# A four-layer graph network on one core: the last attention layer's order rewritten, and spare matmuls at waits

## The chip, the core and the metric

The kernel runs on one core of a Trainium2 chip. A core has five engines that run in parallel, each through its own queue of instructions in order: TensorE (PE, matmuls and transposes), VectorE (DVE), ScalarE (ACT), GpSimd (POOL) and SyncE (SP, which here issues every DMA). They share an on-chip memory, SBUF; PE writes its results into PSUM, from which DVE and ACT read. Engines wait for each other by semaphores. An instruction that waits holds up everything behind it on its engine. The metric is the device time of one execution in microseconds. TensorE's clock has two levels here, 1.2 and 2.4 GHz; the profile prints the granted clock as a share of the upper one.

## What is computed

`x` is 8 batches of 1024 nodes with 128 features, `adj` a 1024x1024 graph. Four graph layers follow one another, each with a residual and a layernorm. The change is in the last one (and adds a few matmuls ahead of it):

```python
def _L3_gnn_ref(h, adj_matrix, W, a):
    Wh = jnp.einsum('bnf,fo->bno', h, W)
    a1, a2 = (a[:Fout, 0], a[Fout:, 0])
    s1 = Wh @ a1
    s2 = Wh @ a2
    e = s1[:, :, None] + s2[:, None, :]
    e = jnp.where(e >= 0, e, ALPHA * e)
    e = jnp.where(adj_matrix[None] == 0, -jnp.inf, e)
    attention = jax.nn.softmax(e, axis=-1)
    return jnp.einsum('bij,bjo->bio', attention, Wh)

x = _layernorm(x + _L0_gnn_ref(...), axis=-1)
x = _layernorm(x + _L1_gnn_ref(...), axis=-1)
x = _layernorm(x + _L2_gnn_ref(...), axis=-1)
x = _layernorm(x + _L3_gnn_ref(x, adj, ...), axis=-1)
```

## The kernel before

The last layer (tag `l3`, semaphores `A3`) works through 8 batches. A batch is cut into 8 row tiles of 128 rows by 1024 columns. Each engine has a function that runs steps r = 0 to 7 for a batch, and its order is written out by hand in the code: there is no scheduler. Batches 1 to 6 run in a loop of two batches, the others are written out. Work on one tile t goes like this:

- DVE, the mask (line 578): T = scores from PSUM plus the mask G, with the row minimum into `small`. It reads one operand from PSUM and one from SBUF.
- POOL, U (line 854): U = 0.2 T + column, and for each pair of tiles the row minimum is made into `negmax` by one tensor_tensor (line 846) and two small tensor_scalars (line 851).
- DVE, W (line 584): T = min(T + column, U), two operands from SBUF.
- ACT, the exponential (line 465), with its row sum.
- PE transposes the tile in eight blocks into psT (line 310), ACT copies them to PT in two halves (line 495), and PE multiplies them with the values hN into psO (line 329). A product there is 128 by 512: it needs all four tiles of a half batch. Each shows as two records in the trace, since it is in fp32.
- For each half batch: ACT copies psO to OT (line 506), PE transposes it back into psB (line 370), DVE scales by 1/rowsum and adds the residual x in one operation (line 609, four of 128x128), then statistics (615, 619), ACT takes ln and exp (453, 456), DVE refines the result with five small operations (664 to 672), POOL normalises (line 864, four of 128x128), and SP writes the half out.

Beside this PE prepares the next batch: transposes of x (line 383), the values and score columns (line 336), and the scores broadcast over rows (line 352), which the next batch's first mask waits for. In the table of positions, `Y_AT`, `LN_EXP_AT`, `REFINE_AT` and `NORM_AT` say at which steps the half batches' parts stand: DVE's residual at r = 3 and 6, the refinement and POOL's normalisation at r = 5 and 7.

T has four tile buffers, U two, psT two halves, psB one. Ahead of the last layer, PE waits at three places that the change touches: at the start for the first inputs (line 397), before layer 1's second matrix product (line 921, after its batchnorm), and before layer 2 (line 933, after the second batchnorm).

## Time and profile before

| | us |
|---|---|
| median of 3 runs | 833.87 (833.19 to 835.13) |
| the profiled execution's own time | 833.68 |
| its span, first to last instruction | 831.9 |
| PE busy | 747.3 (90%) |
| DVE busy | 622.3 (75%) |
| ACT busy | 547.1 (66%) |
| POOL busy | 257.2 (31%) |

The span is what the trace covers; 1.8 us of the execution lie around it. Busy shares are averages over four layers with different limits. The last layer begins at about 564 us and takes the last 268 us; only there has POOL much to do. In the rows below a number in brackets is the idle time of the engine ahead of an instruction, with what ended it.

### The profile page before, as it was taken

The numbers are of one execution on the slowest core, as the hardware profiler recorded it, in microseconds if no ns is written. First come the engines' busy times: TensorE is split into PE (matmuls) and PEld (weight loads), VectorE is DVE, ScalarE is ACT, GpSimd is POOL, SyncE is SP. The second block draws the span as 40 slices with busy tenths as digits, with TensorE's granted clock in tenths as the row PEclk, the third lists the DMA queues.
The fourth block names the chain that finished last, engine by engine and source line by source line (L and its number), as shares of the span: only waits on it lengthen the run. The fifth ranks groups of instructions, "written<-read, shape, count | busy, mean of one in ns | idle before, by whom it ended". The sixth has DMA issues, their size and how long they took to land.

```text
span 831.9 us, 12623 instructions
## 1 busy us (share of the span) xinstructions
PE 747.3 (90%) x3370; PEld 507.7 (61%) x3370; DVE 622.3 (75%) x1630; ACT 547.1 (66%) x1147; POOL 257.2 (31%) x385
## 2 busy tenths in 40 slices
PE   5899999999999999997958899996798898889874
PEld 2666666766666658885425577585665565556542
DVE  2777787877769865776778786538798898898973
ACT  6977686776867765665818724712786786777661
POOL 0110000000000000002015622824567767867761
PEclk9999999999999999998978999999799999999998
DMA  8431011020000000000000000100001011100000
GB/s 311 179 126 51 2 51 32 18 76 0 0 0 0 1 1 0 0 1 0 0 0 1 1 0 1 51 26 0 2 25 52 27 38 38 50 13 13 25 26 25
DMA packets 22967, 26.35 MB, mean 32 GB/s; under 512 B 1168, under 2 KB 18832, under 8 KB 22928
## 3 DMA queue, kind: packets, MB, share of 16 engines
q1 hardware_dynamic: 22928, 25.90, 9.2%
q8 instruction: 16, 0.26, 0.1%
q14 instruction: 23, 0.19, 0.1%
HBM read 17.50 MB, written 4.19 MB: 26 GB/s over the span
## 4 chain that ended last, share of the span: by engine, by line
PE 23%; DVE 20%; issue 10%; ACT 5%; POOL 5%; DVEq 0%; POOLq 0%; ACTq 0%
PE psS L892 7%; PE psS L975 5%; DVE arena L578 4%; DVE arena L584 4%; PE psS L921 4%; DVE arena L609 2%; ACT H L1077 2%; PE psO L329 2%; DVE stats L615 2%; POOL arena L864 1%; POOL small L846 1%; POOL arena L854 1%; ACT arena L1079 1%; PE psT L902 1%; POOL negmax L851 1%
## 5 line engine op out<-in xcount | busy, mean ns | idle before, releaser
L329 PE MATMUL psO<-arena 128*128 128x512 f32 x512 | 240.9, 597 | 0.8 <-ACT arena L506 0.8
L495 ACT COPY arena<-psT 128x512 f32<-128x512 f32 x256 | 137.9, 591 | 88.2 <-PE psT L310 87.4
L465 ACT ACTIVATE arena<-arena,negmax 128x1024 f32<-128x1024 f32 x128 | 148.6, 1161 | 44.5 <-POOL negmax L851 37.9
L310 PE MATMUL psT<-ident,arena 128*128 128x128 f32 x1024 | 137.4, 278 | 36.8 <-ACT arena L465 26.0
L310 PEld LDWEIGHTS psT<-ident,arena 128*128 128x128 f32 x1024 | 117.1, 142 | 69.7 <-issue 43.1
L329 PEld LDWEIGHTS psO<-arena 128*128 128x128 f32 x512 | 88.6, 191 | 68.7 <-issue 68.6
L584 DVE SCALAR_TENSOR_TENSOR arena<-arena 128x1024 f32<-128x1024 f32 x64 | 89.3, 1395 | 10.9 <-POOL arena L854 10.9
L773 POOL TENSOR_SCALAR negmax<-rowmax 128x1 f32<-128x1 f32 x64 | 12.4, 194 | 266.1 <-DVE rowmax L570 266.1
L564 DVE SCALAR_TENSOR_TENSOR arena<-psS,G 128x1024 f32<-128x1024 f32 x64 | 77.8, 1216 | 20.4 <-PE psS L277 19.7
L854 POOL TENSOR_SCALAR arena<-arena 128x1024 f32<-128x1024 f32 x64 | 79.1, 1238 | 40.2 <-DVE small L578 40.2
L570 DVE CUSTOM_DVE_ANT_0 arena<-psS,arena 128x1024 f32<-128x1024 f32 x64 | 78.4, 1224 | 11.2 <-DVE arena L564 8.6
L578 DVE CUSTOM_DVE_ANT_0 arena<-psS,G 128x1024 f32<-128x1024 f32 x64 | 77.6, 1212 | 7.5 <-PE psS L352 2.6
L275 PE MATMUL psS<-FR 128*128 128x512 f32 x128 | 66.7, 521 | 0.4 <-DVE rowmax L570 0.4
L975 PE MATMUL psS<-H,AT 128*128 128x512 f32 x256 | 63.3, 393 | 2.9 <-issue 1.6
L892 PE MATMUL psS<-AT,FR 128*128 128x512 f32 x256 | 59.4, 390 | 0.0
L975 PEld LDWEIGHTS psS<-H,AT 128*128 128x128 f32 x256 | 47.3, 188 | 13.5 <-issue 2.2
L892 PEld LDWEIGHTS psS<-AT,FR 128*128 128x128 f32 x256 | 48.0, 188 | 10.0
L277 PE MATMUL psS<-FR 128*128 128x512 f32 x128 | 51.5, 402 | 0.0
L276 PE MATMUL psS<-FR 128*128 128x512 f32 x128 | 51.0, 399 | 0.0
L609 DVE SCALAR_TENSOR_TENSOR arena<-psB,rsum,X 128x128 f32<-128x128 f32 x128 | 36.0, 342 | 16.8 <-PE psB L370 16.4
L864 POOL TENSOR_SCALAR arena<-arena,rstd,nbias 128x128 f32<-128x128 f32 x64 | 41.8, 666 | 17.0 <-DVE nbias L672 17.0
L957 PE MATMUL psS<-wl2S,arena 128*128 128x384 f32 x128 | 45.1, 505 | 1.3 <-DVE H L1233 1.2
(160 smaller groups left out, 1125.4 us busy)
## 6 DMA issues: line engine op xcount, KB each, us to landing
arena<-xt_dram SPq DMA_DIRECT2D x8, 512.0 KB, 3.6
X<-adj_dram SPq DMA_DIRECT2D x4, 1024.0 KB, 10.3
X<-adjt_dram SPq DMA_DIRECT2D x4, 1024.0 KB, 10.8
X<-x_dram SPq DMA_DIRECT2D x8, 512.0 KB, 4.1
arena<-X SPq DMA_DIRECT2D x8, 512.0 KB, 2.9
out_dram<-arena SPq DMA_DIRECT2D x16, 256.0 KB, 2.3
wl2S<-wl_dram SPq DMA_DIRECT2D x1, 192.0 KB, 9.1
w1tS<-w1t_dram SPq DMA_DIRECT2D x1, 128.0 KB, 11.0
```

What stands on the lines that cost most here:

```text
L275: nc.tensor.matmul(o, hi[:, cs], hi[:, cc], start=True, stop=False)
L310: tr = nc.tensor.transpose(psT[half][:, m * P:(m + 1) * P], T[:, tile % 4, blk * P:(blk + 1) * P], ident[:])
L329: mm = nc.tensor.matmul(psO[:], hN[:, q, m, 0:C], PT[:, hq, m, :], start=(m == 0), stop=(m == NT - 1))
L465: nc.scalar.activation(T[:, r % 4, :], T[:, r % 4, :], ACT.Exp, bias=negmax[:, i:i + 1], scale=-1.0 if L == 3 else 1.0, accum_out=sums[:, ...
L495: nc.scalar.copy(PT[:, hq, half * HT:(half + 1) * HT, j * P:(j + 1) * P], v4(psT[half][:])).then_inc(A["pt_done"], 1)
L564: nc.vector.scalar_tensor_tensor(U[:, r % 2, :], psS[r % 2][:], 0.0, G[:, r, :], EQ, ALU.max).then_inc(A["zero_done"], 1)
L570: nc.vector.tensor_tensor_reduce(t_now, psS[r % 2][:], U[:, r % 2, :], 1.0 / (DOWN * DOWN), -3e38, ALU.subtract, ALU.max, rowmax[:, i:i + ...
L578: nc.vector.tensor_tensor_reduce(t_now, psS[p][:], G[:, r, :], 1.0, CLAMP, ALU.add, ALU.min, small[:, 0, r:r + 1]).then_inc(A["mask_done"], 1)
L584: nc.vector.scalar_tensor_tensor(T[:, rl % 4, :], T[:, rl % 4, :], scol[:, q, rl, 0:1], U[:, rl % 2, :], ALU.add, ALU.min).then_inc(A["w_d ...
L854: nc.gpsimd.tensor_scalar(U[:, r % 2, :], T[:, r % 4, :], 0.2, scol[:, k.p, r, 1:2], ALU.mult, ALU.add).then_inc(A3["u_ok"], 1)
L892: mm = nc.tensor.matmul(psS[p][:, q * HN:(q + 1) * HN], FR[:, p, part, m * P:(m + 1) * P], AT[:, m, q * HN:(q + 1) * HN], start=(m == 0 an ...
L975: mm = nc.tensor.matmul(a_bank(i), a_blk, H[:, 2 * part + kind, m, :], start=(j + part == 0), stop=(j == len(terms) - 1 and part == 1))
```

## The change

The functions that served layers 0 and 3 alike become two sets. Layer 0's keep their order. Layer 3's are `last_pe`, `last_act`, `last_dve`, and POOL's body is rewritten:

- ACT: the exponential of tile r now stands ahead of the copies of tile r-1. The scaling by 1/rowsum is ACT's (`rows`, four ACTIVATEs of 128x128 from PSUM). psO is copied for each pair of tiles.
- PE: values are multiplied for a pair of tiles, 128 by 256, into a half of psO. Each pair takes two steps of four matmuls. The next batch's values and scores come one step earlier.
- DVE: loses the residual. The statistics stand at r = 2 and 6, the refinement at r = 3 and 7, and 1/rowsum is taken in two halves.
- POOL: U comes first, then `small` and `negmax` for each tile alone (not for pairs). The residual is a tensor_tensor of 128x512 (at r = 2 and 6). Normalisation is at r = 3 and 7.
- The end: the last batch's rows are done by DVE as before (`half_rows`), the last pair goes to psS[0], and the last half is normalised by ACT and DVE, two tiles each.
- Spare matmuls whose results nobody reads: 12 transposes at the start, 18 fp32r matmuls of 128x512 before line 921's product, 14 before layer 2 and 16 after its second block of transposes.

```diff
+            def rows(b, h):
+                act.wait_ge(A["back_done"], b * 2 + 1 + h)
+                act.wait_ge(A["rs_ok"], b * 2 + 1 + h)
+                act.wait_ge(A["out_ok"][h], b * 16 + 16)
+                alone(act)
+                for t in range(HT):
+                    y = nc.scalar.activation(Y[:, h, t, :], psB[:, t * P:(t + 1) * P], ACT.Copy,
+                                             scale=rsum[:, h * HT + t:h * HT + t + 1])
+                y.then_inc(A["y0_ok"], 1)
...
+                    if k.cur and with_exp:
+                        exponential(b, p, r)
+                    if k.prev and r == 3 and k.index != B:
+                        rows(b - 1, 1)
+                    if k.cur and r == 7 and k.index != B - 1:
+                        rows(b, 0)
+                    if k.prev and r in (1, 5):
+                        ln_exp(b * 2 - 2 + r // 5, r // 5)
...
+                    if k.cur and r >= 3 or k.prev and r <= 2:
+                        u = (r - 3) % NT
+                        pair, part = u // 2, u % 2
...
+                        for m in range(part * HT, part * HT + HT):
+                            mm = nc.tensor.matmul(o, hN[:, q, m, 0:C],
+                                                  PT[:, pair // 2, m, pair % 2 * 2 * P:(pair % 2 + 1) * 2 * P],
+                                                  start=(m == 0), stop=(m == NT - 1))
...
+                    if k.prev and r in (2, 6):
+                        h = r // 6
+                        pool.wait_ge(A3["y0_ok"], k.b * 2 - 1 + h)
+                        alone(pool)
+                        y = Y[:, h].rearrange("p t c -> p (t c)")
+                        nc.gpsimd.tensor_tensor(y, y, X2[:, bass.ds((k.b - 1) * N + h * HN, HN)],
+                                                ALU.add).then_inc(A3["res_ok"], 1)
...
                         nc.gpsimd.tensor_scalar(U[:, r % 2, :], T[:, r % 4, :], 0.2, scol[:, k.p, r, 1:2],
                                                 ALU.mult, ALU.add).then_inc(A3["u_ok"], 1)
+                        i = k.p * NT + r
+                        nc.gpsimd.tensor_scalar(small[:, 1, r:r + 1], small[:, 0, r:r + 1], scol[:, k.p, r, 0:1], 0.0,
+                                                ALU.add, ALU.add).then_inc(A3["zero_done"], 1)
+                        pool.wait_ge(A3["zero_done"], s + 1)
...
+            for _ in range(12):
+                nc.tensor.transpose(psO[:, 0:P], ident[:], ident[:])
...
+            def keep_running(bank, count):
+                for _ in range(count):
+                    nc.tensor.matmul(bank, AT[:, 0, HN:HN + P], AT[:, 1, HN:N], start=True, stop=True)
...
+            keep_running(psS[1][:, 0:HN], 18)
...
+            keep_running(psT[0][:], 14)
             c_tr(0)
             for b in range(4):
                 c_tr(b + 1)
+                if b == 0:
+                    keep_running(psS[1][:, 0:HN], 16)
...
+            prep = {0: (0,), 1: (1, 2), 2: (3, 4), 3: (5,)}
```

POOL in the last batch, from its first tiles on. Before (`arena` holds T, U and Y; line 854 is U, 846 and 851 the pair's row minima, 864 the normalisation):

```order
L854 TENSOR_SCALAR arena<-arena 128x1024
L846 TENSOR_TENSOR small<-small,arena 128x2
L851 TENSOR_SCALAR negmax<-small 128x1 x2
L854 TENSOR_SCALAR arena<-arena 128x1024 x2
L846 TENSOR_TENSOR small<-small,arena 128x2
L851 TENSOR_SCALAR negmax<-small 128x1 x2
L854 TENSOR_SCALAR arena<-arena 128x1024 x2
L846 TENSOR_TENSOR small<-small,arena 128x2
L851 TENSOR_SCALAR negmax<-small 128x1 x2
L854 TENSOR_SCALAR arena<-arena 128x1024
L864 TENSOR_SCALAR arena<-arena,rstd,nbias 128x128 x4
```

The same place now (1014 is U, 1017 and 1021 a tile's row minimum, 1007 the residual of the half batch before, 970 the normalisation):

```order
L1014 TENSOR_SCALAR arena<-arena 128x1024
L1017 TENSOR_SCALAR small<-small,arena 128x1
L1021 TENSOR_SCALAR negmax<-small 128x1
L1007 TENSOR_TENSOR arena<-arena,X 128x512
L1014 TENSOR_SCALAR arena<-arena 128x1024
L1017 TENSOR_SCALAR small<-small,arena 128x1
L1021 TENSOR_SCALAR negmax<-small 128x1
L1014 TENSOR_SCALAR arena<-arena 128x1024
L1017 TENSOR_SCALAR small<-small,arena 128x1
L1021 TENSOR_SCALAR negmax<-small 128x1
L970 TENSOR_SCALAR arena<-arena,rstd,nbias 128x128 x4
```

U moved ahead of the row minima, these are made for every tile, the residual came in, and the normalisation moved two steps earlier.

PE at the end of the program, before (310 transposes a tile, 329 the values' products, 370 the transposes back):

```order
L310 MATMUL psT<-ident,arena 128x128 x8
L329 MATMUL psO<-arena 128x512 x2
L310 MATMUL psT<-ident,arena 128x128 x8
L329 MATMUL psO<-arena 128x512 x5
L370 MATMUL psB<-ident,arena 128x128 x4
L329 MATMUL psO<-arena 128x512 x5
L370 MATMUL psB<-ident,arena 128x128 x4
```

And now (596, 645 and 575 are the same three):

```order
L596 MATMUL psT<-ident,arena 128x128 x8
L575 MATMUL psB<-ident,arena 128x128 x4
L645 MATMUL psO<-arena 128x256 x4
L596 MATMUL psT<-ident,arena 128x128 x8
L645 MATMUL psO<-arena 128x256 x4
L645 MATMUL psS<-arena 128x256 x8
L575 MATMUL psB<-ident,arena 128x128 x4
```

After the last tile's transposes three groups of four half-width products are left, where ten of full width stood beside them, eight of these behind a copy of psO.

## Rows read from the trace of the kernel before

**Rows 1.** Window of one batch: length; busy PE, PEld, DVE, ACT, POOL; clock; DMA.

```profile
656.20:685.40 29.20, 26.34 (x139) 17.08 (x138) 26.38 (x61) 21.91 (x43) 21.46 (x28) 1.00 0.11 37
```

**Rows 2.** Timeline of DVE in that batch: start, time, engine, line, operation, [idle before].

```profile
664.54 1.28 DVE L584 SCALAR_TENSOR_TENSOR arena<-arena 128x1024 f32<-128x1024 f32 x1 [0.75 <-POOL arena L854]
...
667.37 2.14 DVE L584 SCALAR_TENSOR_TENSOR arena<-arena 128x1024 f32<-128x1024 f32 x1 [0.34 <-POOL arena L854]
...
672.18 1.12 DVE L609 SCALAR_TENSOR_TENSOR arena<-psB,rsum,X 128x128 f32<-128x128 f32 x4 [0.33 <-PE psB L370]
673.34 0.87 DVE L615 BATCH_NORM_STATS2 stats<-arena 128x6 f32<-128x128 f32 x4
...
674.73 1.23 DVE L578 CUSTOM_DVE_ANT_0 arena<-psS,G 128x1024 f32<-128x1024 f32 x1
...
675.88 1.28 DVE L584 SCALAR_TENSOR_TENSOR arena<-arena 128x1024 f32<-128x1024 f32 x1
677.08 1.22 DVE L578 CUSTOM_DVE_ANT_0 arena<-psS,G 128x1024 f32<-128x1024 f32 x1
...
679.42 0.15 DVE L664 TENSOR_TENSOR newt<-newt 128x4 f32<-128x4 f32 x1
...
680.47 1.22 DVE L578 CUSTOM_DVE_ANT_0 arena<-psS,G 128x1024 f32<-128x1024 f32 x1
```

**Rows 3.** Timeline of POOL in the same stretch.

```profile
664.47 0.19 POOL L846 TENSOR_TENSOR small<-small,arena 128x2 f32<-128x2 f32 x1
664.88 1.36 POOL L851 TENSOR_SCALAR negmax<-small 128x1 f32<-128x1 f32 x2 [0.21 <-POOL small L846]
666.21 2.22 POOL L854 TENSOR_SCALAR arena<-arena 128x1024 f32<-128x1024 f32 x2
...
676.19 1.96 POOL L854 TENSOR_SCALAR arena<-arena 128x1024 f32<-128x1024 f32 x1 [2.44 <-DVE small L578]
678.51 1.04 POOL L846 TENSOR_TENSOR small<-small,arena 128x2 f32<-128x2 f32 x1 [0.36 <-DVE small L578]
679.76 0.57 POOL L851 TENSOR_SCALAR negmax<-small 128x1 f32<-128x1 f32 x2 [0.21 <-POOL small L846]
```

**Rows 4.** Groups by form: POOL's two-input addition, ACT's scaling from PSUM.

```profile
L798 POOL TENSOR_TENSOR X<-X,bias 128x1024 f32<-128x1024 f32 x8 | 19.0, 2378 | 35.8 <-PE psT L944 35.8
L1079 ACT ACTIVATE arena<-psS,dcol 128x128 f32<-128x128 f32 x64 | 24.0, 376 | 0.0
```

**Rows 5.** Timeline of DVE at batch 1's first mask.

```profile
602.03 1.23 DVE L578 CUSTOM_DVE_ANT_0 arena<-psS,G 128x1024 f32<-128x1024 f32 x1 [2.61 <-PE psS L352]
```

**Rows 6.** Timelines of DVE, PE and POOL in the last batch and at the end.

```profile
776.42 1.23 DVE L578 CUSTOM_DVE_ANT_0 arena<-psS,G 128x1024 f32<-128x1024 f32 x1 [0.20 <-issue]
...
805.90 1.28 DVE L584 SCALAR_TENSOR_TENSOR arena<-arena 128x1024 f32<-128x1024 f32 x1 [1.10 <-POOL arena L854]
...
807.07 3.54 PE L329 MATMUL psO<-arena 128*128 128x512 f32 x4
810.44 1.04 PE L310 MATMUL psT<-ident,arena 128*128 128x128 f32 x8
...
817.05 4.46 PE L329 MATMUL psO<-arena 128*128 128x512 f32 x10
822.18 0.66 PE L370 MATMUL psB<-ident,arena 128*128 128x128 f32 x4 [0.68 <-ACT arena L506]
...
827.35 1.74 POOL L864 TENSOR_SCALAR arena<-arena,rstd,nbias 128x128 f32<-128x128 f32 x4 [3.86 <-DVE nbias L672]
```

**Rows 7.** Timeline of PE and windows at the waits that get spare matmuls.

```profile
392.50 30.14 PE L921 MATMUL psS<-arena,w2tS 128*128 128x512 f32 x64 [5.81 <-ACT arena L1049]
428.32 1.12 PE L933 MATMUL psO<-ident,arena 128*128 128x128 f32 x4 [5.68 <-DVE arena L1259]
...
436.86 1.97 PE L944 MATMUL psT<-ident,X 128*128 128x128 f32 x8 [3.16 <-DVE X L1224]
...
390.00:395.00 5.00, 2.50 (x3) 1.18 (x4) 1.36 (x11) 4.07 (x6) 1.08 (x4) 0.55 0.00 0
```

More of the change, by code:

```diff
@@ L1117, in _ @@
             later_batches(act, B, l3)
-            after(act, B, l3)
+            l3(Batch(B, B // 2, 0, B), range(6))
+            act.wait_ge(A3["newt_done"], 2 * B)
+            alone(act)
+            for t in range(2):
+                n = norm_act(REG[3][6][:, 1, t, :], rstd[:, 1, t:t + 1], nbias[:, 1, t:t + 1])
+            n.then_inc(A3["norm_act"], 1)
         @block.vector
```

471 lines of the change are left out of this document (294 added, 177 removed).

## The prediction

> **What bounds it now.** I read first the table of busy shares by stage, then the windows of single batches, then the three timelines of one batch, and last the chain of waits. A batch of the last layer takes 29.20 us, with PE and DVE each busy about 26.3 us, ACT 21.9, POOL 21.5 and the clock at its upper level [rows 1]. No engine is full. What sets the pace is an alternation of DVE and POOL: the chain of waits through this stretch runs from the mask to POOL, from U to W, and on to DVE's next mask.
>
> The timelines show why that alternation is stiff. W (line 584) and POOL's operations exclude each other. POOL's U takes 1.12 us when free, and 1.96 where it starts at 676.19, inside a W that began at 675.88; it ends 1.07 after that W's successor starts at 677.08 [rows 2, 3]. The other way round a W takes 2.14 instead of 1.28 where U runs first [rows 2]. The tiny `small` operation takes 0.19 where it comes just before W and 1.04 where it comes inside one; a pair of negmax takes 0.57 free and 1.36 inside [rows 3]. The masks, which read PSUM and one SBUF operand, do not stretch U. So of a tile's 2.35 us on DVE (mask 1.15, W 1.20 by start-to-start times [rows 2]) POOL can work only in 1.15.
>
> The Trainium skill (SBUF — State Buffer, "Who interferes with whom") states this as an exclusive lock between a DVE instruction with two SBUF inputs and a GpSimd instruction that reads SBUF. By that rule alone every microsecond that moves from DVE to GpSimd comes back beside W, and the residual's move would bring nothing. The trace agrees on the lock; what the move does to the pace is worked out from rows here:
>
> **The steady batches.** DVE loses two groups of residuals, 2 x 1.16 us to the next start [rows 2]. Its own work becomes 8 x 2.35 + 2 x 1.38 (statistics) + 2 x 1.05 (refinement) + 0.2 = 23.9 us. PE's stays at about 26.3: 32 products of half width replace 16, so the columns are the same. That is the lower bound of a batch, 26.3. ACT gets eight scalings of 0.38 at most [rows 4] and two more copies: 21.9 + 3 + 0.5, about 25, less than PE.
>
> POOL gains a residual of 128x512 for each half, half of 2378 ns or 1.19 us [rows 4], and one `small` for every tile instead of every pair, at 0.19 to 0.28 [rows 3]. I walk half a batch, with U of tile 1 ending at 0. W(1) 0.04 to 1.24, because `small` just ahead of it is short; negmax(1), blocked, ends 1.47; residual to 2.65, for which DVE waits (1.4 us idle). Then DVE's statistics to 4.05 beside U(2), which ends 3.74. Mask(3) to 5.2, W(2) to 6.4, U(3), blocked, to 7.5; `small`, the 0.21 wait and negmax(3) to 8.2. Four normalisations of 0.435 each (1.74 for four [rows 6]) and W(3) in their midst: to 10.8. U(4) to 11.9, W(4) to 13.1, negmax to 13.4, U(5) to 14.5. Two halves are 29.0. Where the refinement's two-input operations meet U(3) they may wait 0.8, of which the normalisations behind pass on some 0.15, so I take 29.4 a batch: +0.2 against 29.2. The removed 2.3 us of DVE turn into waits for POOL. In this walk ACT and PE are never late by more than 1.4 us, and their lateness does not reach the DVE. Six batches from batch 1's first mask to batch 7's: +1.2.
>
> **The last batch.** From its first mask to the start of its last W it takes 805.90 - 776.42 = 29.5 us [rows 6]. In the walk that stretch is 30.5: +1.0.
>
> **The fill.** Batch 1's first mask waits 2.61 us for PE's score broadcast [rows 5]. This now comes a step earlier, ahead of which values are also a step earlier, so the 2.6 go. The row minima no longer wait for a pair, so the exponential of tile 2, the copies behind it and the transposes that free T come some 0.9 earlier. Together -3.5 (0 to -5).
>
> **The end.** Before, the last W starts at 805.90 and the transposes of the last tile at 810.44, since four records of products at half clock (3.54 us) stand between [rows 6]. Now, with the exponential ahead of the copies, tile 7's transposes start about 3.0 after W and end at 3.9; before they ended at 5.4: -1.5. From there to the last transposes back (822.18) it was 10.9 us: four records, a wait for the copy of psO, and 16 records at 0.43 [rows 6]. Now it is 24 half-width records at 0.215 = 5.2 and a copy of 0.45, 5.6: -5.3. The last normalisation is 0.9 on two engines instead of 1.74 on POOL [rows 6]: -0.85. With the smaller waits about -8 (-5 to -9). The DMA behind it is unchanged. That assumes full clock; at half clock for all 24 records 5.2 would come back.
>
> **Spare matmuls.** Before line 921's product PE is idle 5.81 us, and the clock is at 0.55 in 390 to 395 [rows 7]. The product then takes 30.14 us for 64 records without a gap, where 64 x 0.43 [rows 6] is 27.5. The clock's share of that excess I put at 1.8: 18 fp32r products at about 0.24 are 4.3 us and fit into the 5.81. They hide wholly in the wait, and PE is the bound of this stage, so -1.8 (0 to -2.4). Ahead of layer 2, 14 products take 3.3 us of the 5.68 idle [rows 7]. The eight transposes that follow, those at 436.86 (1.97 us, at half clock) and the first products after them are on a serial path: at full clock they save 0.9 + 0.9 + 1.5 = 3.3. But 2.4 us of idleness remain, and the second 16 products come before the transposes of 436.86. At half clock they are 6.9 us long and end after the time at which those could begin, which costs about 1. I take -2.5 (-3.5 to +1.5). The 12 transposes at the start: PE waits there for its first data, its first products are not the path (ACT's casts of the graph are, which wait for DMA), so 0 (-1 to 0).
>
> **The sum**, against the profiled execution's own 833.68: +1.2 + 1.0 - 3.5 - 8 - 1.8 - 2.5 = -13.6, gives 820.1. The median, 833.87, is 0.2 above that execution, within the spread of the runs. I forecast 820.
>
> **Rivals.**
>
> (1) *The engines overlap further than the walk says* (chance 0.17). If POOL's operations slot between W's without the waits, the batch falls to PE's 26.3 to 27.5. For it: PE and DVE were each full to 26.3, and ACT's idle times (exponential ahead of copies) vanish. Against: POOL's own 8 U, 8 small, 8 negmax, 8 normalisations and 2 residuals are 19.2 us with 1.7 of internal waits, and eight W of 1.20 shut it out, 30.5 in all but for overlap. At 27.7 a batch, seven times -1.7 from my 29.4 gives 808.
>
> (2) *POOL loses the race behind U* (0.09, the case on the other side). `small` starts right behind U, as does W, which waits only for U. If W wins, `small` is blocked for 1.2, and the 0.21 wait and negmax come after it: the next U starts some 0.5 later. Over five to six uninterrupted tiles that is 2.5 to 3 a batch, times seven 17 to 20: 837 to 840. It decides where `small` begins later than W. For it: 1.04 for `small` inside a W [rows 3]. Against: 0.19 with W 0.07 behind it, at 664.47 and 664.54 [rows 2, 3]; but that is a two-element tensor_tensor, and the new one reads a scalar column. The sign turns when more than 0.3 of that 0.5 is paid everywhere.
>
> (3) *The edges gain less* (0.14): the fill is paced by POOL's normalisations anyway (0 instead of -3.5), and the second group of spare matmuls runs at half clock (+1.5 instead of -2.5), the steady part as forecast: 827.6.
>
> My own case has 0.60. **Range**: its own is 815 to 826 (steady batches 28.8 to 29.8, end -5 to -9). Rival 1 reaches 808, rival 3 828; leaving out rival 2 and the far part of rival 1, 809 to 831. Below 0.2%, 1.7 us, a measurement of this kernel cannot tell a change. Faster: 0.60 + 0.17 + 0.13 = 0.88 with part of rival 2's mild end, kept at 0.87; same 0.04; slower 0.09.
>
> **What would show it.** In the changed profile: a batch of 29.0 to 29.8 us; DVE busy about 24 (stretched W included up to 25) and idle before the statistics and before W, with POOL as releaser; POOL busy 26 or more, `small` mostly near 0.2 to 0.3 us and negmax near 1.0; no wait of 2.6 at batch 1's first mask; some 18 us between the last W and the end of the span; clock 1.00 through 390 to 395, line 921's successor in 28 us or less. Wrong would be: a batch under 28.3 (rival 1), `small` at 1.0 with a batch over 30.5 (rival 2), or spare matmuls of over 0.4 us each in the second group with PE's transposes of x waiting behind them (rival 3).

## The result, and the profile after

| | before | after |
|---|---|---|
| median of six runs each | 834.57 (833.19 to 835.13) | 826.39 (824.47 to 828.76) |
| the profiled execution's own time | 833.68 | 826.37 |
| its span | 831.9 | 824.6 |
| PE busy | 747.3 | 759.5 |
| DVE busy | 622.3 | 614.2 |
| ACT busy | 547.1 | 560.3 |
| POOL busy | 257.2 | 288.9 |

The changed kernel is faster: the ratio is 0.9908, with a 95% interval of 0.989 to 0.9926. The forecast was 820.0 with a range of 809 to 831. The direction is right and the median lies inside the range, but the gain is 8.2 us where 13.9 were forecast. Along the profiled executions it is 7.3 where the sum said 13.6, and it is on these two traces that each term can be measured, since the same milestones exist in both. Of the 6.3 us that are missing 2.3 are in the fill and the end, 1.7 in the two stretches with spare matmuls ahead of the last layer, 0.9 in the batches, and 1.4 lie ahead of the first of these places. Of those 1.7 only 0.6 is a shortfall of the spare matmuls; the other 1.0 is a cost of the last layer's new order, which falls ahead of its first mask (see the first experiment).

| stretch | forecast | measured | between which milestones, before and after |
|---|---|---|---|
| up to the product before line 921's | 0 | +1.4 | that product starts at 386.31 and 387.70 |
| line 921's product (now 1099) | -1.8 | -2.4 | its end at 422.64 and 421.62 |
| layer 2, second spare groups | -2.5 | -0.2 | first mask of the last layer at 564.16 and 562.93 |
| the fill | -3.5 | -2.5 | batch 1's first mask at 602.03 and 598.29 |
| six steady batches | +1.2 | +3.4 | batch 7's first mask at 776.42 and 776.12 |
| the last batch | +1.0 | -0.3 | last W starts at 805.90 and 805.29 |
| the end | -8 | -6.7 | span ends at 831.9 and 824.6 |
| sum | -13.6 | -7.3 | |

Windows of the changed kernel, from one batch's first mask to the next one's, for the two batches of one turn of the loop (columns as in [rows 1]):

```profile
658.04:687.24 29.20, 25.73 (x167) 22.50 (x165) 24.85 (x52) 23.29 (x54) 25.25 (x34) 1.00 0.11 36
687.24:717.30 30.06, 28.12 (x172) 24.57 (x172) 24.94 (x52) 24.16 (x56) 26.28 (x36) 0.94 0.10 35
```

A batch was to be 29.4 us with DVE busy about 24 and POOL 26 or more. Against [rows 1] DVE lost 1.5 us of work and POOL gained 3.8 to 4.8. The batch did not get shorter: the load changed sides, and the alternation of the two engines is what it was. From batch 1 on the six take 29.59, 30.16, 29.20, 30.06, 29.20 and 29.62, which the forecast did not have; the mean is 29.64.

POOL in the first of them (start, time, engine, line, operation, idle before):

```profile
664.06 0.29 POOL L1017 TENSOR_SCALAR small<-small,arena 128x1 f32<-128x1 f32 x1
664.56 1.00 POOL L1021 TENSOR_SCALAR negmax<-small 128x1 f32<-128x1 f32 x1 [0.20 <-POOL small L1017]
665.52 1.27 POOL L1007 TENSOR_TENSOR arena<-arena,X 128x512 f32<-128x512 f32 x1
666.77 1.12 POOL L1014 TENSOR_SCALAR arena<-arena 128x1024 f32<-128x1024 f32 x1
...
669.70 1.95 POOL L1014 TENSOR_SCALAR arena<-arena 128x1024 f32<-128x1024 f32 x1 [1.03 <-DVE small L761]
```

and DVE beside it:

```profile
658.04 1.23 DVE L761 CUSTOM_DVE_ANT_0 arena<-psS,G 128x1024 f32<-128x1024 f32 x1 [0.66 <-issue]
...
664.11 1.28 DVE L767 SCALAR_TENSOR_TENSOR arena<-arena 128x1024 f32<-128x1024 f32 x1 [0.15 <-POOL arena L1014]
666.82 0.87 DVE L549 BATCH_NORM_STATS2 stats<-arena 128x6 f32<-128x128 f32 x4 [1.43 <-POOL arena L1007]
...
670.77 0.89 DVE L821 SCALAR_TENSOR_TENSOR newt<-mv,newt 128x4 f32<-128x4 f32 x1
...
687.24 1.22 DVE L761 CUSTOM_DVE_ANT_0 arena<-psS,G 128x1024 f32<-128x1024 f32 x1 [0.19 <-issue]
```

These rows are the walk of the forecast, operation for operation. `small` (line 1017) starts 0.05 ahead of W and is through in 0.29. The `negmax` behind it is inside W and takes 1.00 instead of 0.30 (at 668.37, free). The residual (line 1007) starts as W lets go, and DVE waits 1.43 for it before the statistics, where 1.4 had been worked out. The next U then runs free beside the statistics (1.12), and the U after it starts inside W and takes 1.95. Two rows go beyond the walk. The refinement's second operation, over 128 by 4 numbers, takes 0.89 instead of about 0.16: it was issued while U held the lock. The walk had an allowance for this. And the first mask behind the loop's turn comes 0.66 late without a releaser, where the others have 0.19; among the six batches this happens twice, at 658.04 and 717.30.

What that 0.66 does can be read on POOL, at the turn (first two rows) and in the middle of the same batch:

```profile
657.60 1.74 POOL L970 TENSOR_SCALAR arena<-arena,rstd,nbias 128x128 f32<-128x128 f32 x4
659.56 1.90 POOL L1014 TENSOR_SCALAR arena<-arena 128x1024 f32<-128x1024 f32 x1 [0.22 <-DVE small L761]
...
672.47 2.70 POOL L970 TENSOR_SCALAR arena<-arena,rstd,nbias 128x128 f32<-128x128 f32 x4
675.16 1.12 POOL L1014 TENSOR_SCALAR arena<-arena 128x1024 f32<-128x1024 f32 x1
```

Where DVE is on time, W falls into the midst of the four normalisations, these take 2.70 and the U behind them is free. Where DVE is late, they are through in 1.74 and U is the one to be caught, with 1.90, but it had started earlier. From the late mask at 658.04 to the statistics at 666.82 it is 8.78 us; from the punctual one at 687.24 to those at 696.41 it is 9.17. So the turn costs 0.47 (0.66 - 0.19) in the batch that it ends and 0.39 come back in the next. A pair of batches is 59.26 with a turn, and two without one would be 2 x 29.6 (30.06 less 0.47). By this reading the alternation catches the eye and costs nearly nothing.

The end, on PE, ACT, POOL and DVE of the changed kernel:

```profile
805.73 1.06 PE L596 MATMUL psT<-ident,arena 128*128 128x128 f32 x8 [0.35 <-ACT arena L728]
806.63 0.60 PE L575 MATMUL psB<-ident,arena 128*128 128x128 f32 x4
807.07 1.89 PE L645 MATMUL psO<-arena 128*128 128x256 f32 x8
808.80 1.04 PE L596 MATMUL psT<-ident,arena 128*128 128x128 f32 x8
809.67 1.89 PE L645 MATMUL psO<-arena 128*128 128x256 f32 x8
811.40 3.62 PE L645 MATMUL psS<-arena 128*128 128x256 f32 x16
815.48 0.66 PE L575 MATMUL psB<-ident,arena 128*128 128x128 f32 x4 [0.46 <-ACT arena L702]
```

```profile
806.68 1.15 ACT L676 ACTIVATE arena<-arena,negmax 128x1024 f32<-128x1024 f32 x1 [0.34 <-POOL negmax L1021]
```

```profile
805.27 1.38 POOL L1021 TENSOR_SCALAR negmax<-small 128x1 f32<-128x1 f32 x1 [0.20 <-POOL small L1017]
```

```profile
805.29 1.28 DVE L767 SCALAR_TENSOR_TENSOR arena<-arena 128x1024 f32<-128x1024 f32 x1
```

The last W starts at 805.29. The transposes of the last tile were to start 3.0 behind it and start 3.5 behind it. The last `negmax`, of one number for each row, starts 0.02 before W and is held for all of it, but that costs the exponential next to nothing: `negmax` ends at 806.65, and W, for which the exponential has to wait too, at 806.57. The exponential is through at 807.83. It is PE that is not ready: from 805.73 on it has no idle time, and the transposes of the tile before, four transposes back and eight records of products stand ahead of the last tile's transposes. From these the transposes back start after 6.7 us instead of 11.7 [rows 6], with 24 records of products in 5.35 us.

### The profile page after: what moved, and what is told of

It reads as the page before. It is cut to its first block, busy times and chain, and to the rows that moved or that the text cites. A ratio compares the mean times of both kernels' runs of the same rounds, so it can differ in the third digit from the quotient of the medians.

```text
span 824.6 us, 13469 instructions
## 1 busy us (share of the span) xinstructions
PE 759.5 (92%) x3686; PEld 568.5 (69%) x3686; DVE 614.2 (74%) x1584; ACT 560.3 (68%) x1221; POOL 288.9 (35%) x427
## 4 chain that ended last, share of the span: by engine, by line
PE 24%; POOL 14%; DVE 12%; issue 8%; ACT 5%; POOLq 0%; DVEq 0%; ACTq 0%
PE psS L1068 7%; POOL arena L1014 7%; PE psS L1153 5%; PE psS L1099 3%; POOL arena L970 3%; POOL arena L1007 2%; ACT H L1258 2%; DVE arena L761 2%; DVE stats L549 2%; POOL small L1017 1%; ACT arena L1260 1%; PE psO L645 1%; PE psT L596 1%; PE psT L1078 1%; POOL negmax L1021 1%
## 5 line engine op out<-in xcount | busy, mean ns | idle before, releaser
L645 PE MATMUL psO<-arena 128*128 128x256 f32 x496 | 121.3, 389 | 0.0
L323 PE MATMUL psO<-arena 128*128 128x512 f32 x256 | 120.2, 593 | 0.0
L1014 POOL TENSOR_SCALAR arena<-arena 128x1024 f32<-128x1024 f32 x64 | 91.4, 1428 | 45.5 <-DVE small L761 45.5
L645 PEld LDWEIGHTS psO<-arena 128*128 128x128 f32 x496 | 92.3, 196 | 10.6
L767 DVE SCALAR_TENSOR_TENSOR arena<-arena 128x1024 f32<-128x1024 f32 x64 | 82.5, 1290 | 5.5 <-POOL arena L1014 5.5
L596 PEld LDWEIGHTS psT<-ident,arena 128*128 128x128 f32 x512 | 59.0, 144 | 35.7 <-ACT arena L728 22.8
L307 PEld LDWEIGHTS psT<-ident,arena 128*128 128x128 f32 x512 | 60.2, 141 | 12.6 <-ACT arena L435 4.6
L272 PE MATMUL psS<-FR 128*128 128x512 f32 x128 | 67.1, 524 | 0.5 <-DVE rowmax L507 0.5
L323 PEld LDWEIGHTS psO<-arena 128*128 128x128 f32 x256 | 43.8, 190 | 31.7 <-issue 31.5
L1153 PEld LDWEIGHTS psS<-H,AT 128*128 128x128 f32 x256 | 47.3, 188 | 13.6 <-issue 2.2
## 6 DMA issues: line engine op xcount, KB each, us to landing
X<-adjt_dram SPq DMA_DIRECT2D x4, 1024.0 KB, 11.9
```

The lines of the kernel that those rows point to most:

```text
L307: tr = nc.tensor.transpose(psT[half][:, m * P:(m + 1) * P], T[:, tile % 4, blk * P:(blk + 1) * P], ident[:])
L323: mm = nc.tensor.matmul(psO[:], hN[:, q, m, 0:C], PT[:, hq, m, :], start=(m == 0), stop=(m == NT - 1))
L596: tr = nc.tensor.transpose(psT[half][:, m * P:(m + 1) * P], T[:, tile % 4, blk * P:(blk + 1) * P], ident[:])
L645: mm = nc.tensor.matmul(o, hN[:, q, m, 0:C], PT[:, pair // 2, m, pair % 2 * 2 * P:(pair % 2 + 1) * 2 * P], start=(m == 0), stop=(m == NT - 1))
L767: nc.vector.scalar_tensor_tensor(T[:, rl % 4, :], T[:, rl % 4, :], scol[:, q, rl, 0:1], U[:, rl % 2, :], ALU.add, ALU.min).then_inc(A["w_d ...
L1014: nc.gpsimd.tensor_scalar(U[:, r % 2, :], T[:, r % 4, :], 0.2, scol[:, k.p, r, 1:2], ALU.mult, ALU.add).then_inc(A3["u_ok"], 1)
```

## The experiments

Each time stands beside runs of the kernel before on the same chip. "After" is the changed kernel.

**All spare matmuls out.** After, less these lines:

```diff
-            for _ in range(12):
-                nc.tensor.transpose(psO[:, 0:P], ident[:], ident[:])
...
-            keep_running(psS[1][:, 0:HN], 18)
...
-            keep_running(psT[0][:], 14)
...
-                if b == 0:
-                    keep_running(psS[1][:, 0:HN], 16)
```

> The changed kernel with all four groups of spare matmuls taken out (12 transposes, 18, 14 and 16 products), the last layer as changed. Theory A (the spare matmuls save what the two traces show: the product behind the 18 took 27.73 us instead of 30.14, and the 14 and 16 nearly nothing): about 2.5 us slower than the changed kernel's 826.4, so 829; its line-921 product takes 30 us again. Rival B (the spare matmuls' gain is given back later, and the early fall of the clock at 25 us after the 12 transposes cost 1.4): 826 to 827.5, no difference that can be told.

Measured: 829.67 (827.62 to 831.57), ratio 0.9948 (0.9929 to 0.9968). As theory A had it; all spares together are worth 829.67 - 826.39 = 3.3 us, where 4.3 were forecast.

Beside the kernel before, which has no spares either, this trace shows something else: what the last layer's new order costs ahead of its first mask. From the end of line 921's product to that mask it is 142.56 us here (424.70 to 567.26) and 141.52 before (422.64 to 564.16), 1.0 more. The difference lies behind the start of layer 2's last products (539.76 here, 537.66 before): 27.50 to the mask against 26.50. The values' products for the last layer now stand one step earlier among them (`prep` in the change), and there PE waits for ACT's copy. The row of the changed kernel:

```profile
545.44 0.72 PE L580 MATMUL psB<-w3a,arena 128*128 128x132 f32 x4 [0.68 <-ACT arena L736]
```

Before, the same products (line 336, at 550.95) have no wait. All ten traces with the new order have this wait and 27.4 to 27.6 us for the stretch; the two with the old order have 26.5. No run moves these products back alone.

**Only the second group out**, the 16 matmuls between the transposes of layer 2:

```diff
-                if b == 0:
-                    keep_running(psS[1][:, 0:HN], 16)
```

> The changed kernel without the 16 spare products that stand after layer 2's second block of transposes. Theory A (they end at 436.9 and hold back the transposes of x by about 1 us, but the clock is up behind them): those transposes begin about 1 us earlier but at half clock, and the products behind them take 6.8 instead of 5.4 us: 0 to 1.5 us slower than the changed kernel, 826.5 to 828. Rival B (they only delay): 1 us faster, 825.4.

Measured: 826.61 (824.94 to 827.23), ratio 0.9911 (0.9895 to 0.9927), within theory A. The 16 matmuls bring nothing in total. PE's timeline in this stretch, of this version:

```profile
428.05 0.66 PE L1111 MATMUL psO<-ident,arena 128*128 128x128 f32 x4 [2.46 <-DVE arena L1443]
...
430.62 1.09 PE L1111 MATMUL psO<-ident,arena 128*128 128x128 f32 x4 [1.47 <-POOL arena L956]
...
435.73 1.97 PE L1122 MATMUL psT<-ident,X 128*128 128x128 f32 x8 [3.17 <-DVE X L1408]
437.52 6.31 PE L1135 MATMUL psS<-wl2S,arena 128*128 128x384 f32 x16
443.67 0.60 PE L1111 MATMUL psO<-ident,arena 128*128 128x128 f32 x4
```

and of the changed kernel:

```profile
427.31 1.11 PE L1111 MATMUL psO<-ident,arena 128*128 128x128 f32 x4 [2.47 <-DVE arena L1445]
...
430.75 1.09 PE L1111 MATMUL psO<-ident,arena 128*128 128x128 f32 x4 [1.47 <-DVE arena L1391]
...
432.34 4.58 PE L1049 MATMUL psS<-AT 128*128 128x512 f32 x16
436.76 1.03 PE L1122 MATMUL psT<-ident,X 128*128 128x128 f32 x8
438.04 5.43 PE L1135 MATMUL psS<-wl2S,arena 128*128 128x384 f32 x16 [0.24 <-ACT arena L1252]
443.30 0.60 PE L1111 MATMUL psO<-ident,arena 128*128 128x128 f32 x4
```

With the 16, the clock is back in time: the transposes of x take 1.03 instead of 1.97 and the 16 products behind them 5.43 instead of 6.31. But they end at 436.8 and the transposes must wait behind them. Counted from the second block of transposes (430.62 and 430.75), those of x start after 5.11 without the group and after 6.01 with it. So 0.9 is lost ahead and 1.4 won back behind: up to the next block of transposes (443.67 and 443.30) it is 13.05 without and 12.55 with. That is one execution. In the nine traces with the group the 16 take 4.50 to 5.86 and this piece 12.46 to 13.83, on both sides of 13.05, which agrees with medians that do not differ. The first transposes, 0.66 here and 1.11 in the changed kernel, stand ahead of the group and are not its doing.

**The spares alone**, in the kernel before: the additions above without the rest of the change.

```diff
+            for _ in range(12):
+                nc.tensor.transpose(psO[:, 0:P], ident[:], ident[:])
...
+            keep_running(psS[1][:, 0:HN], 18)
...
+            keep_running(psT[0][:], 14)
+                if b == 0:
+                    keep_running(psS[1][:, 0:HN], 16)
```

> The kernel before with only the four groups of spare matmuls added. Theory A: the product behind the 18 takes 27.7 us instead of 30.1, the rest brings nothing: 834.6 - 2.5 = 832. My prediction had 834.6 - 4.3 = 830.3 for these. Rival B (given back later): 834 to 835.

Measured: 830.31 (828.9 to 833.35), ratio 0.9963 (0.9947 to 0.9979), that is 3.3 us by the medians on that chip (3.1 by the ratio), and the two ways of measuring agree. My expectation of 832 had given the layer 2 groups nothing. The product of line 921 takes 27.73 us, as in the changed kernel, and 30.45 in the version without spares (30.14 in [rows 7]). So 2.4 to 2.7 of the 3.3 are this one product. The rest lies in layer 2: from the product's end to the last layer's first mask it is 140.68 us here (422.72 to 563.40) and 141.52 before, 0.8 less. Of the changed kernel's 8.2 us, some 3.3 are then the spares' and 4.9 the last layer's, its 1.0 ahead of the first mask taken off.

**The residual back on DVE.** After, with the residual and 1/rowsum in one DVE operation for each tile at r = 1 and 5 (four of 128x128, as before), and ACT's scaling and POOL's addition out.

```diff
+                    if k.prev and r in (1, 5):
+                        h = r // 5
...
+                        half_rows(dve, A, Y, b - 1, h)
...
-                        rows(b - 1, 1)
...
-                        rows(b, 0)
...
-                        nc.gpsimd.tensor_tensor(y, y, X2[:, bass.ds((k.b - 1) * N + h * HN, HN)],
-                                                ALU.add).then_inc(A3["res_ok"], 1)
```

> The changed kernel with the residual back on DVE as one operation of four tiles per half batch (at r = 1 and 5, the statistics stay at 2 and 6); ACT's scaling and POOL's addition of 128x512 go. Theory A (W and POOL's operations exclude each other, so what DVE gives to POOL comes back as waiting): a batch takes 28.6 us, no longer than the changed kernel's 29.6; in all 819 to 826, although DVE has 2.3 us more work a batch. Rival B (DVE's own work sets the pace and its idle times would follow): a batch grows by 2.3 to 31.9, in all 842.

Measured: 820.21 (818.99 to 820.83), ratio 0.9838 (0.9822 to 0.9855), as theory A had it. The version that moves less is some 6 us faster than the changed kernel (6.2 by the medians, 5.8 by the ratios). A batch's window:

```profile
655.69:684.21 28.52, 26.41 (x167) 22.37 (x165) 26.74 (x60) 21.62 (x46) 23.07 (x32) 1.00 0.11 37
```

First masks of batches 1 to 7 now stand 28.88 us apart on average instead of 29.64. DVE got its work back, 26.7 us busy instead of 24.9, and the batch is shorter all the same, since the 1.43 us of waiting ahead of each statistics are gone. POOL's operations went down by 2 x 1.27, and 0.76 of that reached the batch. The run also takes the scaling off ACT. That this was not what held the residual shows in the changed kernel's rows: POOL comes to it from its own `negmax` (665.52), without a wait for ACT.

The Trainium skill (SBUF — State Buffer, "Summary: rules for kernel authors") says that where a DVE instruction has two SBUF inputs and the GpSimd instruction reads SBUF, the second to issue waits until the first has finished, and advises to schedule "whichever is off the critical path". The trace agrees on the first: a U of 1.12 that starts 0.31 into a W takes 1.95 (669.70). This run shows what it means for a balance of load: off DVE, 1.16 us become 1.27 on POOL, where they cannot run beside W, while on DVE the residual reads one operand from PSUM, and its four operations take 1.12 whatever POOL does.

**Row minima in pairs again**, to see what one `small` and `negmax` for each tile is worth. After, with:

```diff
-                        nc.gpsimd.tensor_scalar(small[:, 1, r:r + 1], small[:, 0, r:r + 1], scol[:, k.p, r, 0:1], 0.0,
-                                                ALU.add, ALU.add).then_inc(A3["zero_done"], 1)
+                        if r % 2:
+                            pair, turn, i = slice(r - 1, r + 1), k.b * HT + r // 2 + 1, k.p * NT + r
+                            nc.gpsimd.tensor_tensor(small[:, 1, pair], small[:, 0, pair], scol[:, k.p, pair, 0],
+                                                    ALU.add).then_inc(A3["zero_done"], 1)
```

> The changed kernel with POOL's row minima made for pairs of tiles again (one tensor_tensor and two tensor_scalars behind the odd tile's U), everything else as changed. Theory A (the batch is paced by DVE's W and POOL's operations taking turns): the even tiles lose their small and negmax behind U, so the next U starts 0.2 earlier, and the odd tiles pay 0.3 more: a batch 0 to 0.8 us shorter than 29.64, in all 821 to 826. Rival B (the exponentials of even tiles, which now wait for the odd tile, set the pace through the tile buffers): a batch of 30.5 or more, in all over 832.

Measured: 831.42 (829.99 to 834.31), ratio 0.9961 (0.9946 to 0.9975): 5.0 slower than after by the medians, 4.4 by the ratios, and as neither theory had it: above theory A's 826 and below the 832 of rival B. The steady batches have hardly a part in it (29.72 on average against 29.64): there are fewer operations, but two U's now stand in a row, and W loses the race to the second. DVE:

```profile
677.55 2.14 DVE L767 SCALAR_TENSOR_TENSOR arena<-arena 128x1024 f32<-128x1024 f32 x1 [0.32 <-POOL arena L1014]
...
680.76 2.06 DVE L767 SCALAR_TENSOR_TENSOR arena<-arena 128x1024 f32<-128x1024 f32 x1
```

The difference is at the edges. From the layer's first mask to batch 1's it is 37.19 us (561.57 to 598.76) against 35.36 in after. And the span ends 23.6 behind the last W (806.31) instead of 19.3, since the exponential of tile 6 now waits for tile 7's minimum (3.86 us on ACT, to 807.77) and PE, idle for 3.26 meanwhile, runs the next eight transposes in 1.94 instead of 1.06. So single row minima are worth 1.8 in the fill and 4.3 at the end, and 0.5 in the batches between. These add up to 6.6 on the traces; this execution had come to the last layer 1.4 earlier than the changed kernel's (561.57 to 562.93), a spread that the last part of the account comes back to. I had named them in the fill alone, at 0.9.

**Half of the normalisation on ACT.** After, two of the four tiles of each half normalised by ACT:

```diff
-                for t in range(HT):
+                for t in range(tiles):
                     n = norm_pool(Y[:, h, t, :],
...
+                        for t in range(2, HT):
+                            n = nc.scalar.activation(Y[:, h, t, :], Y[:, h, t, :], ACT.Identity,
+                                                     bias=nbias[:, h, t:t + 1], scale=rstd[:, h, t:t + 1])
+                        n.then_inc(A["norm_a"], 1)
```

> The changed kernel with two of the four tiles of each normalisation on ACT instead of POOL (batches 0 to 6). Theory A (POOL and W take turns, and nothing else is late): POOL loses 1.74 us a batch, the batch falls from 29.64 to about 28, in all 814 to 817. Rival B (ACT, at 24 of 29.6 us, or PE paces beside it): no change, 826.

Measured: 822.29 (819.24 to 823.62), ratio 0.9846 (0.9813 to 0.9878). The batches are 29.08 apart, 0.56 less. POOL lost 2 x 0.85 of work, and a third of that reached the batch, so the time lies between theory A (814 to 817) and rival B (826). Where the rest went stands on POOL:

```profile
670.78 0.89 POOL L979 TENSOR_SCALAR arena<-arena,rstd,nbias 128x128 f32<-128x128 f32 x2
672.14 1.96 POOL L1023 TENSOR_SCALAR arena<-arena 128x1024 f32<-128x1024 f32 x1 [0.47 <-DVE small L769]
```

The normalisations are through before W starts, so POOL waits 0.47 for the mask, and the U behind it is now what W catches: 1.96 instead of the 1.12 that stood at 675.16 in the changed kernel.

**The loop written out.** After, with batches 1 to 6 written one after the other on PE, ACT, DVE and POOL:

```diff
-            batches(pool, B, l3)
+            l3(Batch(0, 0, 0, B))
+            unrolled_batches(pool, B, l3)
```

> The changed kernel with batches 1 to 6 of the last layer written out instead of a loop of two (all engines but the one that issues DMAs). Every second batch takes 30.1 us instead of 29.2 in the changed kernel's trace. Theory A (DVE is late at the loop's branch by 0.66 us, so all four normalisations get ahead of W, and the next U is then shut out by W for its whole 1.2): all batches 29.2, in all 3 x 0.87 = 2.6 less, 823.8. Rival B (the alternation comes from the batches' buffers or semaphores): unchanged 826.4.

Measured: 824.82 (824.17 to 826.2), ratio 0.9876 (0.9857 to 0.9895). The batches are 29.51 apart instead of 29.64: 0.8 over six, and the ratio differs from that of after by less than the two intervals, so this alone is not resolved. The alternation of 29.2 and 30.1 is gone (29.66, 29.43, 29.42, 29.80, 29.32, 29.43), and DVE's first mask follows at once:

```profile
658.26 1.22 DVE L767 CUSTOM_DVE_ANT_0 arena<-psS,G 128x1024 f32<-128x1024 f32 x1
```

So the late mask is the loop's turn, and the alternation comes from it. Theory A had all batches at 29.2, and they are 29.5: taking the turn away does not make every batch like the short one. How much a turn costs this run does not settle. Two turns lie between the milestones; paid in full they would be 0.9, and by the reading above, in which most is given back, 0.2. The 0.8 between the two traces is nearer the first, but batches that no turn touches also changed by up to 0.2 (29.62 to 29.43).

**Residual on DVE and half the normalisation on ACT**, the two edits above together:

```diff
+                        half_rows(dve, A, Y, b - 1, h)
...
-                        nc.gpsimd.tensor_tensor(y, y, X2[:, bass.ds((k.b - 1) * N + h * HN, HN)],
...
-                for t in range(HT):
+                for t in range(tiles):
```

> The residual on DVE (as in e3_residual_on_dve, 820.2) and two of four normalisation tiles on ACT (as in e6_half_norm_on_act). Theory A, by the same walk of turns: half a batch 13.8 us, a batch 27.6 and 28.4 at the loop's branch, 28.0 on average against 28.88: 6 to 7 us less than e3, 813.5 to 815. Rival B (DVE is the bound of e3, so POOL's relief brings nothing): 820.

Measured: 815.62 (814.44 to 816.87), ratio 0.9773 (0.9753 to 0.9794), just above theory A's 813.5 to 815 and far from rival B's 820. The batches are 28.22 apart, and DVE is now the bound: busy 26.6 us, with 27.9 from start to start of its own work (8 x 2.34, and for each half 1.42 for the residual, 1.40 for the statistics, 1.78 for the refinement).

**The same, the loop written out.** Both edits, and:

```diff
-            batches(pool, B, l3)
+            l3(Batch(0, 0, 0, B))
+            unrolled_batches(pool, B, l3)
```

> The version with the residual on DVE and half of the normalisation on ACT, its batches 1 to 6 written out instead of looped (all engines but SP). There DVE is the bound: 28.06 us in the first batch of a loop's pair and 28.53 in the second, with an idle time of 0.65 without a releaser at the loop's turn, and of 0.20 to 0.30 otherwise. Theory A (the turn of the loop costs DVE time directly, since nothing else is late): every batch 28.06 to 28.15, first masks of batches 1 to 7 168.5 us apart instead of 169.3, in all -0.5 to -1.5 against the looped version: 814.1 to 815.1. Theory B (instructions of the written-out code arrive late, as many small idle times): the pair's sum stays and the total is 815.6 or more. Theory C (the turn of the loop hides other waits, which then show): within 0.3 of 815.6.

Measured: 810.29 (809.46 to 812.26), ratio 0.9725 (0.971 to 0.9741). This is the fastest version, 15 to 16 us faster than the changed kernel, and beyond the far end of theory A (814.1): all three theories missed. Five of the six batches are 27.5 us and one 27.85.

```profile
650.75:678.24 27.49, 26.28 (x170) 22.74 (x168) 26.46 (x61) 22.97 (x50) 21.82 (x29) 1.00 0.12 39
```

```profile
655.44 1.12 DVE L546 SCALAR_TENSOR_TENSOR arena<-psB,rsum,X 128x128 f32<-128x128 f32 x4
656.77 1.23 DVE L771 CUSTOM_DVE_ANT_0 arena<-psS,G 128x1024 f32<-128x1024 f32 x1 [0.22 <-DVE arena L546]
...
662.81 0.15 DVE L834 TENSOR_TENSOR newt<-newt 128x4 f32<-128x4 f32 x1
...
664.48 1.23 DVE L771 CUSTOM_DVE_ANT_0 arena<-psS,G 128x1024 f32<-128x1024 f32 x1
```

In the looped version the same places read:

```profile
657.59 1.12 DVE L540 SCALAR_TENSOR_TENSOR arena<-psB,rsum,X 128x128 f32<-128x128 f32 x4
659.01 1.23 DVE L765 CUSTOM_DVE_ANT_0 arena<-psS,G 128x1024 f32<-128x1024 f32 x1 [0.30 <-DVE arena L540]
...
665.11 0.16 DVE L828 TENSOR_TENSOR newt<-newt 128x4 f32<-128x4 f32 x1
...
666.89 1.23 DVE L765 CUSTOM_DVE_ANT_0 arena<-psS,G 128x1024 f32<-128x1024 f32 x1
```

From the residual to the next mask it is 1.33 written out and 1.42 looped, from the refinement to the mask behind it 1.67 and 1.78, over the statistics 1.37 and 1.40, and the loop's turn adds 0.45 more in the two batches that end with one (28.53). Twice each, these are 0.46 of the 0.57 between 28.06 and 27.49. So where DVE is the bound, the loop costs it the turn and also some 0.1 at several groups of waits. What takes that 0.1 (in the loop a wait's value is in a register, written out it is a constant) is argued and not shown. Of the 5.2 us between the two spans, 4.0 are in the six batches (169.32 against 165.29 from batch 1's first mask to batch 7's), 0.5 ahead of them, and the rest behind.

**The refinement ahead of W**, in the looped version of the two edits:

```diff
+                    if k.prev and r in (3, 7):
+                        half_refine(dve, A, b * 2 - 2 + r // 7, r // 7)
                     if k.cur and r >= 1 or k.prev and r == 0:
...
-                    if k.prev and r in (3, 7):
-                        half_refine(dve, A, b * 2 - 2 + r // 7, r // 7)
```

> The same version, looped, with DVE's refinement placed between the mask and W at r = 3 and 7 instead of behind W. Behind W one of its two-input operations takes 0.89 instead of 0.16, since U, itself held by that W, runs first: 0.73 twice a batch on the engine that bounds. Theory A (POOL's lock goes to whoever was waiting): ahead of W, U starts as the mask ends, at the same moment as the refinement, so the refinement's first or second operation waits for it as before (0.8 to 1.0) but U itself takes 1.12 instead of 1.95, and W follows 0.9 later: batch 28.0 to 28.3, total 815 to 816.5. Theory B (small operations slip in ahead of U): the refinement takes 0.9 in all instead of 1.8, the batch falls by up to 1.4, total 806 to 811. Theory C (W comes later and U(r) then no longer finds its place, exp and PE are late): batch 28.8 or more, total 819 or more.

Measured: 818.65 (817.89 to 819.32), ratio 0.9821 (0.9806 to 0.9835): slower by 3.0 (medians) or 4.0 (ratios) than with the refinement behind W, between theories A and C. The batches are 28.36 apart. DVE:

```profile
665.26 1.07 DVE L831 TENSOR_SCALAR newt<-newt 128x4 f32<-128x4 f32 x1
...
679.97 0.34 DVE L827 TENSOR_TENSOR newt<-newt 128x4 f32<-128x4 f32 x1 [1.02 <-ACT newt L696]
```

At r = 3 the refinement is blocked as before, in its third operation and for 0.9, since U started at 665.18, while it was under way. At r = 7 it comes before ACT has the ln and exp ready, and waits 1.02 with W behind it. Of the 3.8 us between the two spans (812.6 and 816.4) 0.9 are in the six batches, 0.9 lie ahead of the layer, and 2.1 behind batch 7's first mask, where the refinement waits 1.38 for ACT. An operation of 128 by 4 numbers meets the lock at either side of W.

## Why the forecast was right, and where it missed

**What bounds the kernel: right.** The alternation of DVE and POOL under an exclusive lock was the bound before and is the bound after. That the removed 2.3 us of DVE turn into waits for POOL is in the rows (1.43 ahead of each statistics) and is confirmed by the run with the residual back on DVE, and this is why a change that took 8 us off DVE made no batch shorter. Rival 1, in which the engines overlap further, had 27.7 a batch. It did not come in this kernel. Batches like that, 27.5, do exist, but only when work is taken off POOL and the loop is gone. Rival 2, POOL losing the race behind U, did not come either: `small` is at 0.29 nearly everywhere.

**Steady batches: mis-sized, +3.4 for +1.2.** Two steps of this term failed.

First, the base. I took 29.20 for a batch before from a window [rows 1] whose ends are no milestones. The first masks in [rows 5] and [rows 6] give (776.42 - 602.03) / 6 = 29.07. That is 0.8 over six.

Second, the batch after is 29.64 and not 29.4, 1.4 over six. The walk of half a batch said 14.5, and the allowance for the refinement made 14.7. Beside the walk, the half that begins with the U ending at 693.67 has: statistics at 2.74 (2.65), mask(3) done and W(2) at 5.31 (5.2), U(3) done at 7.58 (7.5), negmax(3) at 8.38 (8.2), normalisations at 11.10 (10.8), U(4) at 12.21 (11.9), U(5) at 14.80 (14.5). No step is missing and each is a little long: the residual 0.07, the gaps at the waits 0.1, the normalisations with a W in them 0.1. The refinement's stall, for which I had allowed, passes nothing on here, since POOL goes from its last `negmax` straight into the normalisations and does not wait for DVE there. In the versions that DVE bounds it costs its full time.

**Last batch: -0.3 for +1.0.** It takes 29.17 from the first mask to the last W where I had 30.5. That is the 29.4 of a batch and one mask of 1.15 more. Such a mask, the next batch's first, stands ahead of the last W of the steady batches, and the last batch has none. The step had been taken from the walk without this difference. In the changed kernel's trace a steady batch has 30.35 from its first mask to its last W (658.04 to 688.39), so the difference is there.

**Fill: -2.5 for -3.5.** The wait of 2.61 for PE's broadcast [rows 5] is gone, and single minima brought their 0.9 and more: the sixth tile's mask comes 22.85 after the first mask (585.78), before 24.08. What is late next had no place in the sum. DVE also normalises layer 2's output here, with one-input operations, and these meet POOL's U now that both come closer together:

```profile
588.13 1.91 DVE L1463 TENSOR_SCALAR X<-X,rstdg,nbiasg 128x128 f32<-128x128 f32 x4
...
592.39 1.81 DVE L1463 TENSOR_SCALAR X<-X,rstdg,nbiasg 128x128 f32<-128x128 f32 x4
...
596.46 1.91 DVE L1463 TENSOR_SCALAR X<-X,rstdg,nbiasg 128x128 f32<-128x128 f32 x4
```

Before, the same three took 1.11, 1.92 and 1.10:

```profile
590.59 1.11 DVE L1277 TENSOR_SCALAR X<-X,rstdg,nbiasg 128x128 f32<-128x128 f32 x4
...
598.32 1.10 DVE L1277 TENSOR_SCALAR X<-X,rstdg,nbiasg 128x128 f32<-128x128 f32 x4
```

That is 1.5 us more in sum, against which stand 0.3 to 0.5 more from the minima than I had counted. The base varies too: from the layer's first mask to batch 1's the kernel before takes 37.87, and the same order with spare matmuls 37.28, so 0.6 of the 2.5 need not be the new order's. The Trainium skill (SBUF — State Buffer, "Who interferes with whom") counts `tensor_scalar` among the operations that can take the shared ports even with a single input. The trace agrees: 0.7 to 0.8 us for each group that meets one. By that rule they should have been in the walk of the fill.

**End: -6.7 for -8.** Three pieces: from the last W to the last tile's transposes -1.0 (forecast -1.5), from these to the transposes back -5.1 (-5.3), behind them -0.6 (-0.85); and 0.35 of "smaller waits" did not come. The step that failed most is the first. The forecast followed W and the exponential and named nothing that PE has to do first, but PE's own queue is what ends last: the last tile's transposes start at 808.80, when the products ahead of them end (1.89 from 807.07), about 1 after the exponential. This is read from the trace; no run takes it apart.

**Spares: 3.7 for 4.3 in the trace, 3.3 in the runs.** The 18 ahead of line 921's product gave -2.4, more than my -1.8: the clock is 1.00 in 390 to 395 instead of 0.55. The groups of layer 2 were put at -2.5. From the end of the product to the start of layer 2's last products they gave -1.25 (115.02 before, 422.64 to 537.66; 113.77 now, 421.62 to 535.39), and the last layer's new order then took 1.04 back before its first mask. This is why the table shows -0.2. The sum has no term for the new order there; the forecast put it at nothing without a reason.

The step that failed in the -2.5 itself is the 0.9 for the first eight transposes. The clock was low at them (1.11 and 1.06, as before), although the 14 had run 2.47 us earlier; in eight of the ten traces with spares the first four took 0.65 or 0.66 after the same wait. What decides between the two stays open. The 16 did about what the text said in this trace: they ran 4.58 at a mixed clock, the transposes of x came 0.9 later than before, and the 1.97 us and 6.95 us behind became 1.03 and 5.43. In other executions the 16 took up to 5.86 and gave nothing.

**Start: +1.4 for 0, and most likely not the change's.** The product before line 921's starts at 387.70 instead of 386.31. In the ten profiled executions of versions that have the 18, these start 0.25 behind that product, between 386.31 and 389.04 us, though the code up to there is the same. So executions differ by up to 2.7 us here. The granted clock in 10 to 30 us goes down in some of them (0.94 in after, 1.00 before), but it does not order them: it was 0.70 with a start at 387.16 and 1.00 at 386.97. The version without any spares starts that product at 388.06, so the 12 transposes do not explain it. What makes the difference stays open. If the 1.4 is chance, the median's 8.2 is a better figure than the traces' 7.3.

Taken together the mechanism was right, and the sizes were off mostly to the side of too much gain: +1.4, +2.3, +1.0, +2.2 and +1.3 against -0.6 and -1.3. One sum among the chances was wrong: 0.60 + 0.17 + 0.13 is 0.90 and not 0.88.

## What to carry to other kernels

Before work is moved from a full engine to a free one, ask what the two share. Here the exclusive lock between W and POOL's operations made the residual's move from VectorE to GpSimd worth less than nothing (29.64 us a batch against 28.88), while moving half the normalisation from GpSimd to ScalarE was worth a third of its weight. Take the base of a steady stretch from the mean over all its batches, and apply the walk to its first and last tiles too, since the two edges held all of this layer's gain, and look at the stage ahead, where the new order cost 1.0. Here the 18 spare matmuls that ended before the work behind them was ready gained 2.4 us on it; the 16 that did not gained nothing in the medians.

## What the runs showed of the hardware

- The lock is met by the smallest operations. A `negmax` of 128x1 took 0.30 free and 1.00 to 1.38 inside W; the refinement's 128x4 operations took 0.89 with two inputs and 1.07 with one (free 0.16 and 0.17), when they met a U.
- Behind a turn of the loop DVE's first instruction comes 0.66 late, where 0.19 stand otherwise. Where POOL and the lock were the bound, the trace shows 0.39 of it given back, and writing out the loop brought 0.8 us in six batches, which the medians do not resolve; where DVE was, it brought 4.0, the turns and shorter waits together.
- Executions of the same code differ by up to 2.7 us in the first 386 us. The DMA share (0.95 to 1.01 in 10 to 30 us) does not tell them apart, nor does the granted clock.
